# One head's columns in the neighbourhood's value product, and an output product in three short passes

## The chip, the cores and the metric

The kernel runs on one core of a Trainium2 chip. The metric is the device time of one launch in microseconds (us), the median of several runs.

## What is computed

Two transformer layers over x of shape (2, 48, 48, 512), each `x = x + attention(groupnorm(x))`, in fp32. Cut to what matters here:

```python
# layer 0: 8 heads of 32 columns see a 7 x 7 neighbourhood, 8 heads of 32 columns see all 2304 positions
qkv = x @ W_qkv + b_qkv
attn = softmax(q * scale . k_neighbours + bias)      # per position, 49 keys
x_na = attn . v_neighbours                           # the value product of the neighbourhood
out = concatenate([x_na, x_self], -1) @ W_proj + b_proj   # the output product of layer 0
# layer 1: 8 heads of 64 columns, causal in one axis, relative biases
y = softmax(scores + bias) @ v
out = y @ Wo                                         # the output product of layer 1
x = x + out
```

## The kernel before, in words

One core works through two batches b. For each, `run_phases` (L474) calls the stages in the same order on every engine: load, norm, neighbourhood attention in two groups of four heads (`na`), full attention in two groups (`selfa`), output product (`outp`), then norm, four groups of causal attention and `outp` again for layer 1, and `final`, which transposes the sum back. Each engine runs its own instruction list in order; semaphores join them, and a stage ends with a barrier (`phase_end`, L468). All data of a batch lies on chip in transposed form (channels on partitions) as XN, 4 x 2304 columns.

**Neighbourhood attention.** A group has 4 heads of 18 tiles of 128 query positions, each with 3 or 4 blocks of 88 keys (`NA_TILES`, L230: per third of the width 3, 4, 4, 4, 4, 3). Heads are taken in pairs. For tile n, PE makes the scores (L939), DVE adds a bias table that POOL has built (L1534 from L1768) and takes the row's maximum, ACT takes the exponential in place in Pb (L1299), PE transposes the blocks (L962), ACT copies them to PT (L1292), PE multiplies them with the values, and DVE divides by the row sum (L1519, L1522). PE's list runs scores(n + 3), transposes(n), value product(n - 1). The value product, `pv` (L942), loads a block of PT as the stationary operand, 128 columns wide, and streams Vb: for each block all 128 columns, those of the four heads of the group, of which DVE then uses the 32 of the head in hand. Both operands are plain F32, and the trace shows each such matmul as two records, each with a weight load of its own. F32R operands (a type with fewer bits, which the kernel otherwise splits into a high and a low part) show one.

**Output stage** (`outp`: SP L815, PE L1165, ACT L1367, DVE L1636). The 2304 positions are 6 chunks of 384 columns. For chunk c PE transposes three tiles of YT into two PSUM banks TP (L1175; the wait at L1173 asks that the bank's last tile has been copied), ACT copies each to yT, half c % 2 (layer 1 in one instruction, L1388; layer 0 in four with the value bias, L1385), and PE multiplies (`products`, L1183): 4 output blocks m, each 4 F32 matmuls into one of four PSUM banks of SC. PE's list is transposes(c), products(c - 1). DVE adds the product and the residual `res` into XN: in layer 1 one instruction (L1669), in layer 0 six of 64 columns which also add `bproj` (L1656), followed in odd chunks by six `bn_stats` (L1665) for the next norm. SP loads `res` into two slots ahead (L824; the slot is free when tile n - 2 has been added) and in layer 0 stores the new x (L832). POOL has nothing in this stage. The matmul helper `mm` has one line, so all its instructions stand under L852.

Of the kernel before, what the change touches and what calls it, by code (L numbers as in the profile page):

```python
# [32 lines left out]
F32 = mybir.dt.float32  # L33
F32R = mybir.dt.float32r
# [7 lines left out]
C = 512  # L42
# [210 lines left out]
def build(nc, a):  # L253
    ctx = ExitStack()
    with ctx:
# [16 lines left out]
        def dram(name, shape):  # L272
# [29 lines left out]
                    [("yT", [P, 2, KC, CH], F32), ("res", [P, 2, CH], F32), ("xs", [P, NT, C], F32),  # L302
                     ("sk", [P, 4, T], F32R), ("gt", [P, 8, RUNP], F32)])
# [6 lines left out]
        yT, res, xs, sk, gt = o["yT"], o["res"], o["xs"], o["sk"], o["gt"]  # L310
# [39 lines left out]
        OV_NA = [OV[:, 0:P], SC[:, 4 * 512:4 * 512 + P]]  # L350
# [97 lines left out]
        s_oy = sem("s_oy")  # L448
        s_om = sem("s_om")
# [95 lines left out]
        def fetch(eng, b):  # L545

            for part in range(3):
                w = NT // 3
                src = a["x"][b, part * w * P:(part + 1) * w * P, :].rearrange("(t p) c -> p t c", p=P)
                eng.dma_start(xs[:, part * w:(part + 1) * w, :], src).then_inc(s_x[part], 16)  # L550
# [299 lines left out]
        def _(pe):  # L850
# [14 lines left out]
            def load(b):  # L865
                if b == 0:
                    pe.wait_ge(s_id, 32)
                for t in range(NT):
                    if t % (NT // 3) == 0:
                        pe.wait_ge(s_x[t // (NT // 3)], b * 16 + 16)  # L870

                    pe.wait_ge(s_xe, b * NT + (CREDIT + t - 1))
                    for k in range(KC):
                        last = nc.tensor.transpose(TP[:, t % 2, k * P:(k + 1) * P],
                                                   xs[:, t, k * P:(k + 1) * P], ident[:, :])
                    last.then_inc(s_xt, 1)
# [43 lines left out]
            def na(b, g):  # L920
# [5 lines left out]
                for hp in range(H0 // 2):  # L926
# [238 lines left out]
            def outp(b, layer):  # L1165
                n0 = b * (2 * NCH) + layer * NCH
                pe.wait_ge(s_wo, b * 32 + 16 * (layer + 1))
                for c in range(NCH):

                    for t in range(3):  # L1170
                        n = 3 * c + t
                        if n >= 2:
                            pe.wait_ge(s_oy, n0 * 3 + (n - 1))  # L1173
                        for k in range(KC):
                            last = nc.tensor.transpose(TP[:, n % 2, k * P:(k + 1) * P],  # L1175
                                                       YT[:, n, k * P:(k + 1) * P],
                                                       ident[:, :])
                        last.then_inc(s_op, 1)
                    if c > 0:
                        products(b, layer, c - 1)  # L1180
                products(b, layer, NCH - 1)

            def products(b, layer, c):  # L1183
                n0 = b * (2 * NCH) + layer * NCH
                pe.wait_ge(s_oy, n0 * 3 + 3 * (c + 1))
                for m in range(KC):
                    n = c * KC + m
                    if n >= 4:
                        pe.wait_ge(s_oa, n0 * KC + (CREDIT + n - 3))
                    for k in range(KC):  # L1190
# [17 lines left out]
        def _(act):  # L1208
# [158 lines left out]
            def outp(b, layer):  # L1367
                n0 = b * (2 * NCH) + layer * NCH
                for c in range(NCH):
                    for t in range(3):  # L1370
# [6 lines left out]
                        dst = yT[:, c % 2, :, t * P:(t + 1) * P]  # L1377
                        if layer == 0:

                            for k in range(KC):  # L1380
                                d_, s_ = dst[:, k, :], src[:, k, :]
                                if k < G0:
                                    d_ = yT[:, c % 2, k, :].rearrange("p (r w c) -> p w r c", w=CW, c=QW)[:, t]
# [17 lines left out]
        def _(dve):  # L1401
# [105 lines left out]
            def na(b, g):  # L1507
# [3 lines left out]
                for hp in range(H0 // 2):  # L1511
# [3 lines left out]
                    def norm_out(n):  # L1515
# [7 lines left out]
                            YT[:, t, bass.ds(g * P + head, D0)], OV_NA[n % 2][:, bass.ds(head, D0)],  # L1523
# [112 lines left out]
            def outp(b, layer):  # L1636
                n0 = b * (2 * NCH * KC) + layer * NCH * KC
                for c in range(NCH):
                    for m in range(KC):
                        n = c * KC + m  # L1640
                        dve.wait_ge(s_om, n0 + (n + 1))
                        dve.wait_ge(s_or[n % 2], n0 * 8 + 16 * (n // 2 + 1))

                        src, add = SC[:, (n % 4) * 512:(n % 4) * 512 + CH], res[:, n % 2, :]
                        if layer == 0:

                            dst = XN[:, m, :].rearrange("p (a g t n) -> p g n a t", a=TG, g=NG1, t=8)
                            dst = dst[:, c // 2, 8 * (c % 2):8 * (c % 2) + 8]
                            src, add = (x.rearrange("p (n a t) -> p n a t", n=QR, t=8) for x in (src, add))
                        else:  # L1650

                            dst = XN[:, m, :].rearrange("p (g n a t) -> p a g t n", g=NG1, n=16, t=8)[:, c]
                            src, add = (x.rearrange("p (g t n) -> p g t n", g=NG1, t=8) for x in (src, add))
                        if layer == 0:
                            for x in range(TG):
                                ins = nc.vector.scalar_tensor_tensor(  # L1656
                                    out=dst[:, :, x], in0=src[:, :, x], scalar=bproj[:, m:m + 1],
                                    in1=add[:, :, x], op0=ALU.add, op1=ALU.add)
                            ins.then_inc(s_oa, 1)
                            if c % 2:  # L1660

                                dve.wait_ge(s_oa, n0 + (CREDIT + n + 1))
                                for x in range(TG):
                                    t = x * NG1 + c // 2
                                    ins = nc.vector.bn_stats(st1[:, m, t, :], XN[:, m, t * P:(t + 1) * P])  # L1665
                                if c == NCH - 1:
                                    ins.then_inc(s_bn, 1)
                        else:
                            nc.vector.tensor_tensor(dst, src, add, ALU.add).then_inc(s_oa, 1)  # L1669
# [184 lines left out]
```

## Time and profile before, and how to read them

| | |
|---|---|
| median of three runs | 4686.11 us (4680.96 to 4688.45) |
| profiled execution, its own time | 4679.08 us |
| span of its trace | 4676.4 us |
| PE busy in the span | 4261.2 us (91%) |
| PEld, DVE, ACT, POOL busy | 69%, 56%, 58%, 56% |
| granted clock of PE, mean share of full speed | 0.958 |

PE is the matmul engine, PEld its weight loads (they run beside matmuls), DVE, ACT and POOL the vector, scalar and general engines, SP the engine that issues the DMAs. A row of a timeline gives start, duration, engine, line, operation, written tile <- read tiles, shapes and xcount; several instructions of one form in a row are merged, and in brackets stands how long the engine had waited before, and for whom. A matmul's duration includes its way through the array, so matmuls overlap; the distance between starts says what one costs. A row of the windows gives the stretch, its length, busy us (count) of PE, PEld, DVE, ACT and POOL, the granted PE clock as a share of 2.4 GHz, the share of the DMA engines, and GB/s. A row of the groups gives count, busy us, mean ns of one, and idle time before.

### The profile page before, as it was taken

Reading aid. Unit: us, or ns where it says so; the run is one execution under the profiler, and the core shown is the slowest. Engines: PE = TensorE matmul, PEld = TensorE weight load, DVE = VectorE, ACT = ScalarE, POOL = GpSimd, SP = SyncE. Lnnn points to the kernel's source line nnn. Section 1 sums busy time; section 2 is a strip of 40 time slices with the busy share of each in tenths; the row PEclk is TensorE's granted clock in tenths of the full one; section 3 lists DMA queues with packets and bytes.
Section 4 is the critical chain, followed back from the end, with each engine's and each line's share of the span. In section 5 each row is a group of like instructions: output and inputs, shape, how many; then the busy total and the mean of one; then the engine's idle time right before and its main releaser. Section 6 shows DMA issues by size and latency. Waiting matters only on the chain.

```text
span 4676.4 us, 67611 instructions
## 1 busy us (share of the span) xinstructions
PE 4261.2 (91%) x22736; PEld 3241.6 (69%) x22736; DVE 2609.9 (56%) x6441; ACT 2695.8 (58%) x4575; POOL 2608.4 (56%) x2751
## 2 busy tenths in 40 slices
PE   5999999999987989889979999999999788989899
PEld 3877666666656777767659866666666476768686
DVE  3655777477554554545345657765775454646363
ACT  2755888578713545545336758875876154536372
POOL 1432888488804655646313438884886064738291
PEclk7999999999998989999989999999999899999999
DMA  5340000000042233232342400000000423232322
GB/s 189 75 100 15 18 18 9 18 18 18 9 119 86 80 86 90 72 105 57 107 148 58 90 18 18 19 6 19 19 17 28 133 69 103 57 102 63 103 62 95
DMA packets 188057, 294.21 MB, mean 63 GB/s; under 512 B 22660, under 2 KB 161890, under 8 KB 182314
## 3 DMA queue, kind: packets, MB, share of 16 engines
q1 hardware_dynamic: 185362, 285.17, 22.3%
q10 hardware_dynamic: 2352, 4.72, 0.3%
q8 instruction: 184, 3.01, 0.3%
q14 instruction: 159, 1.30, 0.1%
HBM read 163.41 MB, written 56.53 MB: 47 GB/s over the span
## 4 chain that ended last, share of the span: by engine, by line
PE 74%; DVE 8%; ACT 5%; POOL 5%; issue 3%; DMA 2%; SPq 2%; POOLq 0%; DVEq 0%; ACTq 0%
PE SC L852 38%; PE TP L852 18%; PE OV L852 13%; POOL QS L1778 4%; PE TP L962 3%; DVE YT L1571 2%; DVE cmax L1622 2%; ACT Pb L1323 2%; DVE cmax L1577 2%; ACT PHI L1328 2%; DMA q_d<-QLc 1%; PE TP L1175 1%; DVE un L1566 0%; PE TP L1098 0%; PE SC L1098 0%
## 5 line engine op out<-in xcount | busy, mean ns | idle before, releaser
L1778 POOL TENSOR_TENSOR QS<-Pb,PHI 128x384 fp32r<-128x384 f32 x1344 | 1318.8, 1011 | 413.0 <-ACT PHI L1328 412.0
L1791 POOL TENSOR_TENSOR QLc<-Pb,QHc 128x384 fp32r<-128x384 f32 x1008 | 998.5, 1016 | 761.2 <-ACT QHc L1359 745.8
L1323 ACT ACTIVATE Pb<-SC 128x768 f32<-128x768 f32 x864 | 701.5, 812 | 313.7 <-PE SC L852 302.4
L1357 ACT ACTIVATE Pb<-SC 128x768 f32<-128x768 f32 (+1 forms) x528 | 414.1, 784 | 352.5 <-PE SC L852 351.5
L1328 ACT ACTIVATE PHI<-SC 128x768 fp32r<-128x768 f32 (+1 forms) x864 | 573.7, 664 | 0.0
L1577 DVE TENSOR_REDUCE cmax<-SC 128x1 f32<-128x512 f32 x732 | 459.5, 628 | 115.7 <-PE SC L852 115.4
L852 PE MATMUL SC<-XN,Wg 128*128 128x384 f32 x1536 | 503.6, 490 | 17.3 <-SPq L470 16.3
L1577 DVE TENSOR_REDUCE cmax<-TP 128x1 f32<-128x512 f32 x708 | 449.5, 635 | 110.3 <-PE TP L852 110.0
L852 PE MATMUL SC<-QS,KST 128*128 128x384 f32 x1728 | 506.7, 374 | 1.7 <-issue 1.7
L852 PE MATMUL SC<-KST,QS 96*128 96x512 f32 (+3 forms) x1020 | 432.6, 428 | 42.9 <-DVE cmax L1577 27.2
L852 PEld LDWEIGHTS SC<-XN,Wg 128*128 128x128 f32 x1536 | 292.7, 191 | 220.5 <-issue 23.0
L1359 ACT ACTIVATE QHc<-SC 128x768 fp32r<-128x768 f32 (+1 forms) x528 | 410.6, 778 | 0.0
L852 PEld LDWEIGHTS SC<-QS,KST 128*128 128x128 f32 x1728 | 323.7, 191 | 118.0 <-issue 40.7
L1622 DVE TENSOR_REDUCE cmax<-SC 128x1 f32<-128x512 f32 (+3 forms) x432 | 266.2, 616 | 240.5 <-PE SC L852 235.8
L1622 DVE TENSOR_REDUCE cmax<-TP 128x1 f32<-128x512 f32 (+3 forms) x432 | 272.6, 631 | 183.1 <-PE TP L852 177.4
L852 PE MATMUL SC<-QA,KA 128*128 128x384 f32 x1008 | 369.4, 366 | 0.0
L852 PE MATMUL SC<-QB,KB 113*128 113x384 f32 x1008 | 349.2, 346 | 0.0
L852 PE MATMUL TP<-KST,QS 96*128 96x512 f32 x708 | 309.4, 437 | 22.8 <-DVE cmax L1577 18.7
L852 PE MATMUL SC<-KB,QM 113*128 113x512 f32 (+3 forms) x592 | 180.8, 350 | 133.6 <-issue 59.3
L852 PEld LDWEIGHTS SC<-KST,QS 96*128 96x128 f32 (+1 forms) x1020 | 195.4, 193 | 114.9 <-DVE cmax L1577 78.0
L852 PE MATMUL TP<-QHc,V 128*65 128x384 f32 x1008 | 263.7, 343 | 5.8 <-POOL QLc L1791 5.6
L852 PE MATMUL OV<-QHc,V 128*65 128x384 f32 x1008 | 264.3, 343 | 0.3 <-POOL QLc L1791 0.3
(165 smaller groups left out, 8197.3 us busy)
## 6 DMA issues: line engine op xcount, KB each, us to landing
QM<-q_d SPq DMA_DIRECT2D x96, 288.0 KB, 3.8
QB<-q_d SPq DMA_DIRECT2D x96, 288.0 KB, 3.7
res<-res_d SPq DMA_DIRECT2D x96, 192.0 KB, 2.4
KB<-KA SPq DMA_DIRECT2D x96, 192.0 KB, 3.9
QA<-q_d SPq DMA_DIRECT2D x192, 96.0 KB, 2.6
KST<-KH SPq DMA_DIRECT2D x48, 288.0 KB, 4.2
QB<-anx_d SPq DMA_DIRECT2D x96, 144.0 KB, 5.6
Wg<-in_wgrp SPq DMA_DIRECT2D x17, 768.0 KB, 4.2
```

Source lines behind the costliest of these rows:

```text
L852: return nc.tensor.matmul(*args, skip_group_check=True, **kw)
L962: last = nc.tensor.transpose(TP[0:BAND, n % 2, k * P:(k + 1) * P], Pb[:, (n % 4) * 512 + k * BAND:(n % 4) * 512 + (k + 1) * BAND], ident[: ...
L1175: last = nc.tensor.transpose(TP[:, n % 2, k * P:(k + 1) * P], YT[:, n, k * P:(k + 1) * P], ident[:, :])
L1323: nc.scalar.activation(dst.rearrange("p (k n) -> p k n", k=2), ST[:, n % 2, :, 0:CH], ACT.Exp).then_inc(f_ex, 1)
L1328: nc.scalar.activation(dst.rearrange("p (k n) -> p k n", k=w), ST[:, n % 2, 0:w, 0:CH], ACT.Exp).then_inc(f_eh, 1)
L1357: nc.scalar.activation(Pb[:, o:o + w * CH].rearrange("p (k n) -> p k n", k=w), ST[:, n % 2, 0:w, 0:CH], ACT.Exp).then_inc(c_ex, 1)
L1359: nc.scalar.activation(PHI1[:, n % 3, 0:w * CH].rearrange("p (k n) -> p k n", k=w), ST[:, n % 2, 0:w, 0:CH], ACT.Exp).then_inc(c_eh, 1)
L1571: nc.vector.tensor_tensor(YT[:, c * UT:(c + 1) * UT, bass.ds((G0 + g) * P + j * D0, D0)], un.ap(), scale, ALU.mult).then_inc(f_nr, 1)
L1577: nc.vector.tensor_reduce(cmax[:, m + c:m + c + 1], bank[:, 0:SELF_CHUNKS[c][1]], AX.X, ALU.max).then_inc(f_cm, 1)
L1622: nc.vector.tensor_reduce(cmax[:, m + k:m + k + 1], bank[:, 0:w], AX.X, ALU.max)\
L1778: nc.gpsimd.tensor_tensor(PLO[:, n % 3, k * CH:(k + 1) * CH], Pb[:, o:o + CH], PHI[:, n % 3, k * CH:(k + 1) * CH].bitcast(F32), ALU.subtract)\
L1791: nc.gpsimd.tensor_tensor(PLO1[:, n % 3, k * CH:(k + 1) * CH], Pb[:, o:o + CH], PHI1[:, n % 3, k * CH:(k + 1) * CH].bitcast(F32), ALU.subt ...
```

## The change

In the neighbourhood's value product only the 32 columns of the head in hand are streamed and written. In the output stage yT and Wo are each split into a high and a low part in F32R, and an F32 matmul is replaced by three F32R ones: high x high, high x low, low x high. ACT makes the high parts, DVE the low ones. The wait for Wo goes from PE to ACT, and PE waits for DVE's low parts. In layer 0 the bias `bproj` is added on ACT to the loaded residual, and DVE's six instructions for a tile become one. The buffer for x is split in two, so that the new tiles can lie beside the second. Cut to what matters:

```diff
-        OV_NA = [OV[:, 0:P], SC[:, 4 * 512:4 * 512 + P]]
+        OV_NA = [OV[:, 0:D0], SC[:, 4 * 512:4 * 512 + D0]]
...
+                        head = hp * (2 * D0) + (n // NT) * D0
                         for k in range(nb):
                             last = mm(OV_NA[n % 2], PT[0:BAND, n % 2, k * P:(k + 1) * P],
-                                      Vb[0:BAND, cw * NB + lo + k, :],
+                                      Vb[0:BAND, cw * NB + lo + k, head:head + D0],
                                       start=(k == 0), stop=(k == nb - 1))
...
-                pe.wait_ge(s_wo, b * 32 + 16 * (layer + 1))
...
                         if n >= 2:
-                            pe.wait_ge(s_oy, n0 * 3 + (n - 1))
+                            pe.wait_ge(s_ol, n0 * 3 + (n - 1))
...
-                pe.wait_ge(s_oy, n0 * 3 + 3 * (c + 1))
+                pe.wait_ge(s_ol, n0 * 3 + 3 * (c + 1))
                 for m in range(KC):
                     n = c * KC + m
+                    if c == 0:
+                        pe.wait_ge(s_wl, (b * 2 + layer) * KC + (m + 1))
...
                     for k in range(KC):
-                        last = mm(SC[:, (n % 4) * 512:(n % 4) * 512 + CH], Wo[:, k, m * P:(m + 1) * P],
-                                  yT[:, c % 2, k, :], start=(k == 0), stop=(k == KC - 1))
+                        w = slice(m * P, (m + 1) * P)
+                        mm(bank, WoH[:, k, w], yH[:, c % 2, k, :], start=(k == 0), stop=False)
+                        mm(bank, WoH[:, k, w], yL[:, c % 2, k, :], start=False, stop=False)
+                        last = mm(bank, WoL[:, k, w], yH[:, c % 2, k, :], start=False, stop=(k == KC - 1))
...
+                    if c == 0:
+                        act.wait_ge(s_wo, b * 32 + 16 * (layer + 1))
+                        for m in range(KC):
+                            w = slice(m * P, (m + 1) * P)
+                            nc.scalar.activation(WoH[:, :, w], Wo[:, :, w], ACT.Copy).then_inc(s_wh, 1)
+                    for m in range(KC if c and layer == 0 else 0):
+
+                        n = (c - 1) * KC + m
+                        act.wait_ge(s_or[n % 2], n0 * KC * 8 + 16 * (n // 2 + 1))
+                        nc.scalar.activation(res[:, n % 2, :], res[:, n % 2, :], ACT.Identity,
+                                             bias=bproj[:, m:m + 1]).then_inc(s_ob, 1)
...
+                def lows(c):
+
+                    for t in range(3):
+                        n = 3 * c + t
+                        dve.wait_ge(s_oy, n0 // KC * 3 + (n + 1))
...
+                        if layer:
+                            nc.vector.tensor_tensor(lo, src, hi.bitcast(F32), ALU.subtract).then_inc(s_ol, 1)
+                            continue
+                        for k in range(KC):
...
+                            ins = nc.vector.scalar_tensor_tensor(
+                                out=l_, in0=s_, scalar=bqkv[:, k, 2:3], in1=h_.bitcast(F32),
+                                op0=ALU.add, op1=ALU.subtract)
+                        ins.then_inc(s_ol, 1)
...
                         if layer == 0:
 
+                            dve.wait_ge(s_ob, b * (NCH * KC) + (n + 1))
...
-                        if layer == 0:
-                            for x in range(TG):
-                                ins = nc.vector.scalar_tensor_tensor(
-                                    out=dst[:, :, x], in0=src[:, :, x], scalar=bproj[:, m:m + 1],
-                                    in1=add[:, :, x], op0=ALU.add, op1=ALU.add)
-                            ins.then_inc(s_oa, 1)
...
+                        nc.vector.tensor_tensor(dst, src, add, ALU.add).then_inc(s_oa, 1)
...
+                lows(0)
+                for m in range(KC):
+                    w = slice(m * P, (m + 1) * P)
+                    dve.wait_ge(s_wh, (b * 2 + layer) * KC + (m + 1))
+                    nc.vector.tensor_tensor(WoL[:, :, w], Wo[:, :, w], WoH[:, :, w].bitcast(F32), ALU.subtract)\
+                        .then_inc(s_wl, 1)
+                for c in range(1, NCH + 1):
+                    if c < NCH:
+                        lows(c)
+                    tiles(c - 1)
```

## Rows read from the trace of the kernel before

**Rows 1.** Windows by stage: neighbourhood attention, first batch, first group of heads.

```profile
122.50:234.40 111.90, 103.82 (x864) 100.84 (x864) 74.60 (x364) 86.00 (x220) 54.00 (x74) 0.95 0.35 78
```

**Rows 2.** Timeline, neighbourhood attention, 202 to 206 us: start, us, engine, line, operation.

```profile
202.15 0.59 ACT L1299 ACTIVATE Pb<-Pb,nmax 128x352 f32<-128x352 f32 x1 [0.15 <-DVE nmax L1540]
...
203.32 0.59 ACT L1299 ACTIVATE Pb<-Pb,nmax 128x352 f32<-128x352 f32 x1
...
204.64 0.37 PE L852 MATMUL SC<-KST,QS 128*128 128x264 f32 x1
...
205.18 0.97 PEld L852 LDWEIGHTS OV<-Vb,PT 88*128 88x128 f32 x8
205.29 1.06 PE L852 MATMUL OV<-Vb,PT 88*128 88x128 f32 x8
...
206.10 0.41 PE L852 MATMUL SC<-KST,QS 128*128 128x352 f32 x1
```

**Rows 3.** Timeline of PE, then of PEld, in layer 1's attention.

```profile
1584.60 0.34 PE L852 MATMUL SC<-QB,KB 113*128 113x384 f32 x1
...
1585.13 0.51 PE L852 MATMUL TP<-QHc,V 128*65 128x384 f32 x2
...
1585.65 0.45 PE L852 MATMUL SC<-KB,QM 113*128 113x128 f32 x3
...
1586.75 0.41 PEld L852 LDWEIGHTS SC<-KB,QM 113*128 113x128 f32 x3 [0.16 <-DVE cmax L1622]
```

**Rows 4.** Timeline of PE in layer 1's attention, three transposes of 65 columns.

```profile
1701.35 0.35 PE L1103 MATMUL SC<-ident,PT 65*128 65x65 f32 x3
```

**Rows 5.** Timeline, output stage of layer 1, second batch.

```profile
4583.53 4.66 PE L1175 MATMUL TP<-ident,YT 128*128 128x128 f32 x24 [0.80 <-POOLq L470]
...
4588.04 10.49 PE L852 MATMUL SC<-yT,Wo 128*128 128x384 f32 x32
...
4598.36 1.04 PE L1175 MATMUL TP<-ident,YT 128*128 128x128 f32 x8
...
4598.56 0.83 DVE L1669 TENSOR_TENSOR XN<-SC,res 128x384 f32<-128x384 f32 x1 [1.77 <-PE SC L852]
4598.99 1.09 ACT L1388 ACTIVATE yT<-TP 128x512 f32<-128x512 f32 x2 [10.16 <-PE TP L1175]
...
4600.14 2.10 PE L852 MATMUL SC<-yT,Wo 128*128 128x384 f32 x6
```

**Rows 6.** Timeline, output stage of layer 0, first batch: start and chunk boundaries.

```profile
1278.61 1.06 PE L1175 MATMUL TP<-ident,YT 128*128 128x128 f32 x8 [0.95 <-POOLq L470]
...
1284.76 11.46 PE L852 MATMUL SC<-yT,Wo 128*128 128x384 f32 x32
...
1322.00 3.21 ACT L1385 ACTIVATE yT<-TP,bqkv 128x128 f32<-128x128 f32 x12 [9.44 <-PE TP L1175]
...
1334.01 1.04 PE L1175 MATMUL TP<-ident,YT 128*128 128x128 f32 x8
...
1335.53 1.26 DVE L1665 BATCH_NORM_STATS2 PT<-XN 128x6 f32<-128x128 f32 x6
...
1336.34 1.13 PE L852 MATMUL SC<-yT,Wo 128*128 128x384 f32 x3
```

**Rows 7.** Low parts on DVE: timeline (query), groups of instructions (values).

```profile
103.53 0.87 DVE L1486 SCALAR_TENSOR_TENSOR QL<-SC,bsel,QH 128x128 fp32r<-128x128 f32 x3 [0.72 <-ACT QS L1268]
...
L1505 DVE TENSOR_TENSOR V<-TP,V 128x512 fp32r<-128x512 f32 x16 | 11.1, 692 | 60.3 <-ACT V L1282 60.3
```

**Rows 8.** DMA issues, 1336 to 1358 us: count, KB, median us to landing.

```profile
res_d<-XN SPq DMA_DIRECT2D x4, 384.0 KB, 3.2
res<-res_d SPq DMA_DIRECT2D x6, 192.0 KB, 2.3
```

**Rows 9.** Windows: start of layer 0's output stage; final stage of transposes.

```profile
1282.00:1285.00 3.00, 2.80 (x12) 2.08 (x12) 0.00 (x0) 2.83 (x11) 0.00 (x0) 0.50 0.00 0
...
2353.00:2356.00 3.00, 2.66 (x18) 1.71 (x18) 1.38 (x2) 1.23 (x3) 0.00 (x0) 1.00 0.92 339
```

More of the change, by code:

```diff
@@ L301, in build @@
                      ("QM", [P, 2, NG1, CH], F32R), ("V1", [P, NT, H1, 2 * V1W], F32R)],
-                    [("yT", [P, 2, KC, CH], F32), ("res", [P, 2, CH], F32), ("xs", [P, NT, C], F32),
-                     ("sk", [P, 4, T], F32R), ("gt", [P, 8, RUNP], F32)])
+                    [("xs0", [P, NT, C], F32), ("sk", [P, 4, T], F32R), ("gt", [P, 8, RUNP], F32)],
+                    [("xs1", [P, NT, C], F32), ("yH", [P, 2, KC, CH], F32R), ("yL", [P, 2, KC, CH], F32R),
+                     ("res", [P, 2, CH], F32), ("WoH", [P, KC, C], F32R), ("WoL", [P, KC, C], F32R)])
         QH, QL, KH, KL, KST, QS = o["QH"], o["QL"], o["KH"], o["KL"], o["KST"], o["QS"]
@@ L309, in build @@
         PHI1, PLO1 = (x[:, :].rearrange("p (s n) -> p s n", s=3) for x in (QHc, QLc))
-        yT, res, xs, sk, gt = o["yT"], o["res"], o["xs"], o["sk"], o["gt"]
+        xs, sk, gt = [o["xs0"], o["xs1"]], o["sk"], o["gt"]
+        yH, yL, res, WoH, WoL = o["yH"], o["yL"], o["res"], o["WoH"], o["WoL"]
         YF = YT[:, :, :].rearrange("p t c -> p (t c)")
@@ L448, in build @@
         s_oy = sem("s_oy")
+        s_ol = sem("s_ol")
+        s_ob = sem("s_ob")
+        s_wh = sem("s_wh")
+        s_wl = sem("s_wl")
         s_om = sem("s_om")
@@ L1368, in outp @@
                 n0 = b * (2 * NCH) + layer * NCH
-                for c in range(NCH):
-                    for t in range(3):
+                for c in range(NCH + 1):
+                    for t in range(3 if c < NCH else 0):
                         n = 3 * c + t
@@ L1637, in outp, with tiles @@
                 n0 = b * (2 * NCH * KC) + layer * NCH * KC
-                for c in range(NCH):
+                def lows(c):
+                    for t in range(3):
+                        n = 3 * c + t
+                        dve.wait_ge(s_oy, n0 // KC * 3 + (n + 1))
+                        src = TP[:, n % 2, :].rearrange("p (k n) -> p k n", k=KC)
+                        part = slice(t * P, (t + 1) * P)
+                        hi, lo = yH[:, c % 2, :, part], yL[:, c % 2, :, part]
+                        if layer:
+                            nc.vector.tensor_tensor(lo, src, hi.bitcast(F32), ALU.subtract).then_inc(s_ol, 1)
+                            continue
+                        for k in range(KC):
+                            l_, s_, h_ = lo[:, k, :], src[:, k, :], hi[:, k, :]
+                            if k < G0:
+                                l_, h_ = (y[:, c % 2, k, :].rearrange("p (r w c) -> p w r c", w=CW, c=QW)[:, t]
+                                          for y in (yL, yH))
+                                s_ = s_.rearrange("p (r c) -> p r c", c=QW)
+                            ins = nc.vector.scalar_tensor_tensor(
+                                out=l_, in0=s_, scalar=bqkv[:, k, 2:3], in1=h_.bitcast(F32),
+                                op0=ALU.add, op1=ALU.subtract)
+                        ins.then_inc(s_ol, 1)
+                def tiles(c):
                     for m in range(KC):
@@ L1650, in outp @@
                         else:
+                            dve.wait_ge(s_or[n % 2], n0 * 8 + 16 * (n // 2 + 1))
                             dst = XN[:, m, :].rearrange("p (g n a t) -> p a g t n", g=NG1, n=16, t=8)[:, c]
                             src, add = (x.rearrange("p (g t n) -> p g t n", g=NG1, t=8) for x in (src, add))
-                        if layer == 0:
+                        nc.vector.tensor_tensor(dst, src, add, ALU.add).then_inc(s_oa, 1)
+                        if layer == 0 and c % 2:
+                            dve.wait_ge(s_oa, n0 + (CREDIT + n + 1))
                             for x in range(TG):
-                                ins = nc.vector.scalar_tensor_tensor(
-                                    out=dst[:, :, x], in0=src[:, :, x], scalar=bproj[:, m:m + 1],
-                                    in1=add[:, :, x], op0=ALU.add, op1=ALU.add)
-                            ins.then_inc(s_oa, 1)
-                            if c % 2:
-                                dve.wait_ge(s_oa, n0 + (CREDIT + n + 1))
-                                for x in range(TG):
[L1664 to L1669, printed above, removed]
+                                t = x * NG1 + c // 2
+                                ins = nc.vector.bn_stats(st1[:, m, t, :], XN[:, m, t * P:(t + 1) * P])
+                            if c == NCH - 1:
+                                ins.then_inc(s_bn, 1)
+                lows(0)
[8 more added lines that the diff above has]
+                    tiles(c - 1)
             def final(b):
```

12 lines of the change are left out of this document (6 added, 6 removed).

## The prediction

> **What bounds the kernel now.** I read the windows by stage first, then the timeline inside the two stages that the change touches, then the groups of instructions for prices. In the neighbourhood attention PE is busy 103.8 of 111.9 us, in each of four such stretches [rows 1]. The reader is to see in the timeline that a tile with four blocks takes 1.46 us from one scores matmul to the next (204.64 to 206.10), and that 0.97 us of it are eight weight loads and 1.06 us the eight matmul records beside them [rows 2]. PE and its weight loads are both full there, and it matters which of the two would bind alone. ACT, when nothing holds it, needs 1.17 us from one exponential to the next (202.15 to 203.32) [rows 2]. In the output stage of layer 1 the 32 records of a chunk start at 4588.04, the next transposes at 4598.36, the next products at 4600.14: 10.32 us of products and a gap of 1.78 [rows 5]. In layer 0 the gap is 2.33 (1334.01 to 1336.34) [rows 6]. PE is the bound, and in the gap it waits for ACT's copy.
>
> **The value product.** It keeps all of its weight loads: 4 groups x 4 heads x (4 x 4 + 2 x 3) x 3 thirds = 1056 blocks, two records each, 2112 loads of 128 columns. Only the streamed columns fall, from 128 to 32. What does a load cost where the matmul beside it is short? Three loads of 128 columns take 0.41 us and eight take 0.97, so five more cost 0.56, or 0.112 each [rows 2, 3]. The three were loaded for F32R matmuls that stream 128 columns in one record; these three take 0.45 us [rows 3], with a step of about 0.11 although a record of theirs has half the work of one of the value product. So the load sets the step, the value product's too, and streaming a quarter of the columns leaves 8 x 0.112 = 0.9 us per tile as it is. I take **0 us**. Bounds: if the load alone ran at 0.107, the step would gain 0.005 x 8 x 192 four-block tiles = 7 us; if it ran at 0.115, it would lose 5. The last matmul of a tile ends some tens of ns sooner; DVE divides four tiles later, so nothing waits for that. The other end of the range is a rival below.
>
> **The output product on PE.** 48 F32R records replace 32 of F32. Four starts of F32R matmuls with 384 columns stand at 1584.60 to 1585.13, three steps of 0.177 [rows 3]. 48 x 0.177 = 8.5 us against 10.32: 1.83 us less per chunk, 11.0 per stage of six chunks, 44 in the four stages. That is the gain; the rest gives most of it back.
>
> **The gap, layer 1.** The third tile of transposes waits for a TP bank, now until DVE has made the low part (s_ol) where ACT's copy was enough (s_oy). From the first transposes (0): ACT's copy starts at 0.63 and lasts 0.60 (4598.99, two in 1.09) [rows 5]. DVE has added the last tile by 1.03 (4598.56 plus 0.83) [rows 5], so it is free. The low part of 512 columns costs 0.69, by the values' low part [rows 7]: 1.28 to 1.97. Then the third transposes, with some 0.55 until products, as today: products at 2.55 against 1.78. Four of these gaps per stage (chunks 2 to 5 are transposed between products) cost 4 x 0.77 = **3.1 us**.
>
> **The gap, layer 0.** ACT's four copies take 3.21 / 3 = 1.07 [rows 6], ending at 1.79. DVE needs four instructions of 128 columns: three take 0.87, a single one some 0.35, so a step is 0.26 and four take 1.13 [rows 7]. After an even chunk DVE is free: low part 1.83 to 2.96, products at 3.5. After an odd one DVE first adds the tile and takes six bn_stats, 1.26 us [rows 6], and the bias comes a little late (below): products at about 4.3. Two gaps of each, 15.6 against 4 x 2.33 = 9.3: **6.3 us** more. The one instruction in place of six (0.83 [rows 5] for about 1.29) is what keeps DVE from being later still; at the end of the stage it saves 0.4.
>
> **The bias on ACT and SP's queue.** ACT waits for the residual's DMA (s_or), and behind that wait stand the copies of the next chunk. SP's order stays: a load goes out when tile n - 2 is added, stores stand between in odd chunks. From one tile to the next but one: add 0.83, landing 2.3 [rows 8], bias 0.6 (a 512-column copy's price [rows 5], an upper end), add of the next; with about 0.3 of semaphores 4.1 us. Two products take 24 x 0.177 = 4.25. It just fits, so I take 0.25 us at odd chunks and nothing else; the cover is 0.15 us thin, and a landing at the stores' 3.2 [rows 8] is a rival. POOL has no work in the stage.
>
> **The start of a stage.** ACT's wait for Wo costs nothing: its DMA was issued in the stage of the norm, with a whole attention between (L630); with that cover gone it would be one landing, 3.2 us by the stores [rows 8]. New are four ACT copies and four DVE subtractions of 512 columns for WoH and WoL. ACT's stand ahead of its copies of chunk 1, so low parts, TP bank and products of chunk 0 wait for them in a row. Layer 1: copy and low part of tile 0 end at 2.0, transposes and copy of tile 2 at 3.35, four WoH copies of 0.6 to 0.7 at 6.2, the copy of tile 3 at 6.8, its low part (after the last WoL at 6.9) at 7.65, last transposes at 8.2. Today 4583.53 to 4588.04, 4.5 us [rows 5]: **3.7 us** more. Layer 0 by the same steps with 1.1 us for each copy and low part: about 10.75 against 6.15 (1278.61 to 1284.76) [rows 6]: **4.6 us** more. Lower end, if the WoH copies overlapped to 0.5 each: 0.8 less in each.
>
> **The clock.** At layer 0's start PE, after some us of waits, has a granted clock of 0.50 of full speed, 1.2 GHz [rows 9], and the first 32 records take 11.46 us for 10.49 [rows 5, 6], a loss of 1.0. With about 6 us of PE mostly waiting ahead of the products the clock should be low for longer, so more of the first chunk runs at 1.2 GHz. Between nothing and a whole chunk (8.5) I take 1.2 us more in layer 0 and 2.0 in layer 1, nearest to the row that shows it.
>
> **The sum.** Layer 1, per stage: -11.0 + 3.1 + 3.7 + 2.0 = -2.2. Layer 0: -11.0 + 6.3 + 4.6 + 1.2 - 0.4 = +0.7. Two of each: -3.0 us, value product 0. The profiled execution would go from 4679.1 to 4676.1; it stood 7 us under the median, so I put the median at 4686.1 - 3.0, about **4683 us**. A measurement of this kernel can tell some 0.2%, 9.4 us, from no change; this is inside. With the bounds of the value product (-7, +5) and of the starts and clock the case itself runs from 4673 to 4695.
>
> **Rivals.**
> *The load does not bind (faster).* Three transposes of 65 columns, which load 128 too, take 0.35 us [rows 4] where the three of rows 3 took 0.45: a step of some 0.06. If plain loads did the same beside short matmuls, the value product would lose 0.4 us per tile and ACT's 1.17 would bind: 0.29 x 192 = 56 us, 4627; half of it, 4655. Against it stands that the three plain loads were not faster than 0.11. 10%. The Trainium skill, TensorE: Matmul & The Clock Gate, section Back-to-back issue gap, gives about 81 ns per matmul with its load at 128 streamed columns in a real kernel; by that the eight would take 0.65 us and the tile 0.24 less, an estimate of 46 us gained. The rows show 0.11 for it here.
>
> *The gaps stay (faster).* If the low parts fall beside other work, so that PE's gaps are those of today, 2 x 3.1 + 2 x 6.3 = 18.8 us come back: 4664. For it: nothing else queues on DVE at that moment in layer 1. Against: the wait is in PE's list, and ACT and DVE read the same bank one after the other. 20%.
>
> *The residual comes late (slower).* The cycle of two tiles in layer 0 has 0.15 us to spare. If landings rise to the stores' 3.2 us [rows 8], each pair is 0.8 late, decided from a landing of some 2.5 on; with ACT's copies of the next chunk queued behind the bias, and the low parts behind DVE's late tile, some 1.5 us per chunk in 12 chunks, 18 us: net +15, 4701. For it: loads and stores then share a shorter stage. 16%.
>
> *The clock falls in the neighbourhood attention (slower).* With a quarter of the value product's columns the transposes become the largest part of what PE streams there. If the grant were 1.2 GHz, PE's 104 us in four stretches would double: about +400, 5080. Against it: a stretch of transposes alone, 18 in 3 us, keeps a grant of 1.00, 2.4 GHz [rows 9], and the changed tile streams no less than that. 4%. The Trainium skill, same page, section Part 4: PE-mode transpose, says that the full clock does not engage for transposes, by which this rival would be the likeliest. The 1.00 of rows 9 speaks against that here.
>
> **How the numbers follow.** Forecast 50%, rivals 10, 20, 16 and 4. The forecast's own range touches both bounds, with 2 of its 50 as faster and none to speak of as slower. Faster: 10 + 20 + 2 = 32%; slower: 16 + 4 = 20%; same 48%. The range reaches from half of the first rival, 4655, to the third at 4701 with its landing a little worse, 4704; outside lie the rest of the first rival, the last, and the tails.
>
> **What would show it.** Right: the value product's records keep steps of 0.11 and the stretch its 112 us; chunk periods of 11.0 (layer 1) and about 12.4 (layer 0) with products of 8.5; the first products 3.7 to 4.6 us later in their stage, PE waiting for DVE's low parts. Wrong: a neighbourhood stretch more than 2 us from 112, gaps under 2 or over 5 us, F32R steps away from 0.177, or DVE waiting for ACT's bias in most tiles of layer 0.

## The result, and the profile after

The changed kernel takes **5031.39 us** (5030.29 to 5031.81) against 4687.28 in the same comparison (4680.96 to 4689.53): a ratio of 1.0736, 95% interval 1.0717 to 1.0755, 344 us slower. The span of its profiled execution is 5029.5 us, and PE's mean granted clock is 0.881 where it was 0.958.

The windows of the changed kernel, one inside each of the four neighbourhood stretches, say where the time is (columns as in [rows 1]):

```profile
127.00:317.00 190.00, 186.64 (x860) 179.03 (x860) 72.81 (x358) 79.59 (x216) 51.43 (x71) 0.50 0.20 44
370.00:568.00 198.00, 193.19 (x872) 182.89 (x873) 73.16 (x360) 79.59 (x216) 57.42 (x77) 0.50 0.20 44
2620.00:2817.00 197.00, 193.00 (x886) 184.85 (x887) 73.21 (x360) 79.59 (x216) 54.44 (x74) 0.50 0.20 44
2866.00:3064.00 198.00, 194.14 (x874) 183.41 (x875) 73.12 (x360) 79.83 (x218) 57.42 (x77) 0.50 0.20 44
```

The reader is to see the granted clock: 0.50, which is 1.2 GHz, over almost 200 us, four times. In [rows 1] the same work took 111.9 us at a mean of 0.95. DVE, ACT and POOL are as busy as before (73 and 74.6 us, 80 and 86, 51 to 57 and 54): nothing but PE became slower. The first output stage begins at 1447.47 us (below) and began at 1278.61 [rows 6]: 168.9 us for the two stretches ahead of it, 84.4 each. The second batch's two lose 85.6 each in the trace. Four of 84.4 are 338 of the 344 us.

The timeline of the changed kernel's PE, one tile of four blocks, answers to [rows 2]:

```profile
201.21 0.64 PE L858 MATMUL SC<-KST,QS 128*128 128x352 f32 x1
201.65 1.05 PE L969 MATMUL TP<-ident,Pb 128*88 128x128 f32 x4
202.49 1.75 PE L858 MATMUL SC<-Vb,PT 88*128 88x32 f32 x8
204.06 0.64 PE L858 MATMUL SC<-KST,QS 128*128 128x352 f32 x1
```

From one scores matmul to the next it is 2.85 us. Eight value products with 32 columns take 1.57 us from the first start to the next matmul; eight with 128 columns took 0.81 (205.29 to 206.10 [rows 2]). PE waits for nothing here, each of its steps is longer.

The timeline of the changed kernel's output stages, first the start of layer 0's, then layer 1's of the second batch, answers to [rows 5, 6]:

```profile
1447.47 1.06 PE L1181 MATMUL TP<-ident,YT 128*128 128x128 f32 x8 [0.94 <-POOLq L476]
...
1457.44 1.11 PE L1181 MATMUL TP<-ident,YT 128*128 128x128 f32 x4 [2.33 <-DVE yL L1678]
1458.20 0.67 PE L858 MATMUL SC<-yH,WoH 128*128 128x384 f32 x1
...
4939.84 1.06 PE L1181 MATMUL TP<-ident,YT 128*128 128x128 f32 x8 [0.80 <-POOLq L476]
...
4958.03 1.04 PE L1181 MATMUL TP<-ident,YT 128*128 128x128 f32 x8
4960.04 0.66 PE L1181 MATMUL TP<-ident,YT 128*128 128x128 f32 x4 [0.98 <-DVE yL L1670]
4968.86 1.03 PE L1181 MATMUL TP<-ident,YT 128*128 128x128 f32 x8
```

The wait moved to DVE's low part (yL), as the diff says. A chunk of layer 1 takes 10.83 us (4958.03 to 4968.86), 11.0 were predicted; layer 0's products begin 10.73 us after the first transposes, 10.75 were predicted.

### The profile page after: what moved, and what is told of

Its sections match the earlier page's. It is cut to its first block, busy times and chain, and to the rows that moved or that the text cites. A ratio compares the mean times of both kernels' runs of the same rounds, so it can differ in the third digit from the quotient of the medians.

```text
span 5029.5 us, 68403 instructions
## 1 busy us (share of the span) xinstructions
PE 4577.3 (91%) x23120; PEld 3636.4 (72%) x23120; DVE 2659.7 (53%) x6397; ACT 2716.2 (54%) x4639; POOL 2604.7 (52%) x2751
## 4 chain that ended last, share of the span: by engine, by line
PE 75%; DVE 8%; POOL 5%; ACT 5%; issue 3%; DMA 2%; SPq 2%; POOLq 0%; DVEq 0%; ACTq 0%
PE SC L858 38%; PE TP L858 16%; PE OV L858 14%; PE TP L969 4%; POOL QS L1828 4%; DVE YT L1593 2%; DVE cmax L1644 2%; ACT Pb L1334 2%; DVE cmax L1599 2%; ACT PHI L1339 1%; DMA q_d<-QLc 1%; PE TP L1181 0%; DMA res<-res_d 0%; DVE un L1588 0%; PE TP L1105 0%
## 5 line engine op out<-in xcount | busy, mean ns | idle before, releaser
L858 PE MATMUL SC<-KST,QS 96*128 96x512 f32 (+3 forms) x1020 | 487.5, 483 | 42.7 <-DVE cmax L1599 27.2
L1303 ACT ACTIVATE PT<-TP 88x512 f32<-88x512 f32 (+1 forms) x288 | 160.3, 556 | 408.6 <-PE TP L969 407.7
L1818 POOL TENSOR_TENSOR tab<-tmpt,colm 128x264 f32<-128x264 f32 x144 | 112.5, 781 | 441.6 <-DVE cmax L1556 438.3
L858 PEld LDWEIGHTS SC<-KST,QS 96*128 96x128 f32 (+1 forms) x1020 | 232.8, 230 | 114.6 <-DVE cmax L1599 77.7
```

Source lines behind the costliest of these rows:

```text
L858: return nc.tensor.matmul(*args, skip_group_check=True, **kw)
L1303: nc.scalar.activation(PT[0:BAND, n % 2, 0:nb * P], TP[0:BAND, n % 2, 0:nb * P], ACT.Copy).then_inc(n_ev, 1)
L1818: nc.gpsimd.tensor_tensor(tab[:, k % TAB_RING, 0:nr, :], tmpt[:, 0:nr, 0:BW], cols, ALU.add).then_inc(n_tab, 1)
```

## The experiments

No kernel below leaves work out; some add idle matmuls, whose operands lie on chip anyway and whose results nobody reads. The theories are those that each expectation names: a letter holds only there, and in the last two S is the theory that the clock's level is the whole loss. Experiments 3, 4 and 6 are single runs. The run of the kernel before beside them is 4681.14 us (first four), 4680.08 (next four) and 4683.15 (last two).

**1. The value product alone.** The kernel before, with 32 columns and nothing else; DVE's division reads the product at its new place.

```diff
-        OV_NA = [OV[:, 0:P], SC[:, 4 * 512:4 * 512 + P]]
+        OV_NA = [OV[:, 0:D0], SC[:, 4 * 512:4 * 512 + D0]]
...
-                                      Vb[0:BAND, cw * NB + lo + k, :],
+                                      Vb[0:BAND, cw * NB + lo + k, head:head + D0],
...
```

> The kernel before with the value product's 32 columns alone, the output product as before. Theory C (the clock: with 32 columns PE is granted 1.2 GHz all through the four neighbourhood stretches, 196 us each for 112): 4687 + 4 x 86 = 5030 us, granted clock about 0.5 in each stretch. Theory S (a short matmul with a weight load of its own costs more by itself): also about 5030, but the loss would show at a full clock. Theory O (the output stage's new splits cause the loss): 4687, unchanged.

5022.47 us (5019.19 to 5024.87), ratio 1.0730 (1.0713 to 1.0746), with a granted clock of 0.50 from 127 to 317 us, and likewise in the other three stretches. So 341 of the 344 us come with the narrow value product alone.

**2. The output product alone.** The changed kernel, with the value product set back to 128 columns.

> The kernel after with the value product back at 128 columns, so the output product's change alone. Theories C and S: the neighbourhood stretches go back to 112 us and the total is that of the output stages alone, 4680 to 4692 us (by the trace of after: some 2 to 6 us more in each of layer 0's, some 4 less in each of layer 1's). Theory O: about 5030.

4689.11 us, ratio 1.0015 (1.0006 to 1.0023): 8.0 us slower, where the prediction had 3.0 us gained. From an output stage's first transposes to PE's first instruction of the next stage, the trace of this run against that of the kernel before has +5.9 and +5.3 us in layer 0, +1.0 and -4.0 in layer 1; together 8.3. The total lies in the expected range, one stage of layer 1 does not gain the 4 us that were expected of it. Its timeline at two chunk boundaries of layer 0, and the windows of the gap after the first of them, of the products' beginning and of their rest, then of the stage:

```profile
1299.39 1.04 PE L1180 MATMUL TP<-ident,YT 128*128 128x128 f32 x8
1302.39 0.66 PE L1180 MATMUL TP<-ident,YT 128*128 128x128 f32 x4 [1.96 <-DVE yL L1677]
1302.80 0.42 PE L858 MATMUL SC<-yH,WoH 128*128 128x384 f32 x1
...
1304.26 0.52 PE L858 MATMUL SC<-yH,WoH 128*128 128x384 f32 x1
1304.58 0.52 PE L858 MATMUL SC<-yL,WoH 128*128 128x384 f32 x1
...
1312.78 1.04 PE L1180 MATMUL TP<-ident,YT 128*128 128x128 f32 x8
1316.19 0.66 PE L1180 MATMUL TP<-ident,YT 128*128 128x128 f32 x4 [2.38 <-DVE yL L1677]
1316.61 0.42 PE L858 MATMUL SC<-yH,WoH 128*128 128x384 f32 x1
```

```profile
1299.40:1302.80 3.40, 1.44 (x14) 1.20 (x12) 2.41 (x8) 2.18 (x8) 0.00 (x0) 1.00 0.42 115
1303.70:1307.10 3.40, 3.40 (x13) 3.40 (x12) 1.81 (x5) 1.53 (x5) 0.00 (x0) 0.53 0.00 0
1307.10:1312.70 5.60, 5.60 (x34) 5.60 (x33) 5.22 (x20) 1.04 (x2) 0.00 (x0) 1.00 0.72 202
...
1289.00:1363.00 74.00, 64.56 (x338) 63.24 (x336) 46.89 (x142) 27.81 (x76) 0.00 (x0) 0.88 0.39 112
```

The gaps are 3.41 and 3.83 us. In the gap the grant is still 1.00; just behind it, while PE is full, it is 0.53, with a step of 0.32 us in place of 0.17. From the last transposes to the next chunk's it takes 10.39 us (1302.39 to 1312.78); in layer 1 of the changed kernel, without such a fall, 8.82 (4960.04 to 4968.86 above). The difference of 1.57 us comes back at four boundaries of the stage. Behind the old kernel's gaps of 2.33 us the grant did not fall.

The Trainium skill, TensorE: Matmul & The Clock Gate, section HAM oscillation — how this bites in real kernels, describes a loop that waits in every step and so begins every step's matmuls at the low clock. The 0.53 behind this gap, in which PE waits 1.96 us, agrees in kind; by that, each of the four boundaries would lose time, and the trace shows such a fall at all four.

In layer 1 the stage of the first batch gains nothing, and a residual comes late in it once. DVE waits 1.88 us for it before it adds the first chunk's last two tiles, and chunk 2's low parts stand behind that add in its list:

```profile
2299.40 1.45 DVE L1699 TENSOR_TENSOR XN<-SC,res 128x384 f32<-128x384 f32 x2 [1.88 <-DMA res<-res_d]
...
2301.43 1.11 PE L1180 MATMUL TP<-ident,YT 128*128 128x128 f32 x4 [3.86 <-DVE yL L1669]
```

PE waits 3.86 us there, where the other boundaries of this layer cost 0.98, and the grant falls to 0.50 behind it. In the kernel before DVE waits for the same loads, 1.92 us at 2291.97 and 1.80 at 2295.37, and PE waits 0.26 us for them.

**3. Half the columns.** The changed kernel with the 64 columns of a pair of heads.

```diff
-        OV_NA = [OV[:, 0:D0], SC[:, 4 * 512:4 * 512 + D0]]
+        OV_NA = [OV[:, 0:2 * D0], SC[:, 4 * 512:4 * 512 + 2 * D0]]
...
-                                      Vb[0:BAND, cw * NB + lo + k, head:head + D0],
+                                      Vb[0:BAND, cw * NB + lo + k, head:head + 2 * D0],
```

> The kernel after with 64 columns (those of the two heads of a pair) in the value product. Theory C: two outcomes only, the stretch at a granted clock of about 0.95 and 112 us (total as with 128 columns, some 4687), or at about 0.5 and close to 200 us (total some 5030 to 5060). Theory S: a full clock and a stretch in between, or no shorter than with 32 columns by less than a few us.

4977.91 us, one run, none of the totals expected. Windows of its first stretch on either side of 245 us, and of its second:

```profile
127.00:244.00 117.00, 113.45 (x520) 108.22 (x520) 45.36 (x222) 49.82 (x136) 36.44 (x50) 0.50 0.33 72
247.00:272.00 25.00, 25.00 (x220) 24.65 (x218) 18.24 (x91) 20.77 (x55) 12.91 (x18) 1.00 0.01 2
335.00:530.00 195.00, 191.34 (x869) 181.91 (x870) 73.17 (x360) 79.60 (x216) 54.59 (x75) 0.50 0.20 44
```

The same loop ran at 0.50 for 117 us and then, with no wait between, at 1.00 to the end of the stretch. The fourth stretch did the same near its end, the second and third never. So the loop can stay at either level.

**4. Idle matmuls in each tile.** The changed kernel, with two idle F32R matmuls of 384 columns ahead of each tile's value product.

```diff
+                        if base + n < FILL:
+                            for _ in range(2):
+                                mm(FB[n % 2], QH[:, 0:P], KH[:, 0:CH], start=True, stop=True)
...
                         pe.wait_ge(n_nr, m0 + (CREDIT + n - 1))
+                        fill(n, m0 - n0)
```

> The kernel after (32 columns) with two more F32R matmuls of 384 columns per tile on PE, which write unused columns of the value product's PSUM bank; they are work that nobody reads. Theory C: if they bring the grant back to 1.00, the tile takes 1.46 + 2 x 0.18 = 1.8 us, a stretch some 140 us instead of 196, the total some 4800, less than 5031 with work added. Theory S: a stretch longer by 72 x 0.35 = 25 us or more, 221 us, total above 5130, at whatever clock.

5162.78 us, one run. Windows of its third stretch, on either side of 2833 us:

```profile
2709.00:2832.00 123.00, 119.65 (x514) 115.32 (x515) 39.32 (x192) 42.46 (x116) 31.73 (x44) 0.50 0.30 67
2836.00:2880.00 44.00, 44.00 (x359) 43.49 (x357) 25.34 (x126) 29.03 (x77) 18.50 (x26) 1.00 0.01 1
```

The filling did not bring the clock back: three stretches stayed at 0.50, the third rose part of the way in. So theory C's condition, a grant of 1.00, was hardly met. The total lies where theory S put it, but tells nothing between the theories, since the idle work itself costs twice as much at 1.2 GHz.

**5. A warm start.** The changed kernel, with idle F32R matmuls (24, and 32 behind the first three scores) at the start of each stretch, where PE otherwise waits 3.9 us. BURST is 32, and `burst(n)` issues n times `mm(OV[:, 0:CH], KH[:, 0:P], KH[:, 0:CH], start=True, stop=True)`.

```diff
+                burst(24)
                 pe.wait_ge(s_lo, (group_index("na", b, g) + 1) * (2 * NCH))
...
+                    if hp == 0:
+                        burst(BURST)
```

> The kernel after (32 columns) with idle F32R matmuls of 384 columns on PE at the start of each neighbourhood stretch only: 24 while PE waits for its operands and 32 after the first scores, nobody reads them. From the 64-column run, where two stretches rose to the full clock halfway and stayed there to their end. Theory H (the changed loop holds whichever level it has): the stretches begin at 2.4 GHz and keep it, 112 to 120 us each, total 4690 to 4730. Theory C in its plain form (32 columns are too little to hold 2.4 GHz): the grant falls again within the stretch, about 190 us each, total 5000 or more. Beside it, the step of the narrow value product at a full clock: 0.11 us if the weight load binds, 0.06 if not.

4860.26 us, ratio 1.0384 (1.0367 to 1.0401), half of the loss, and between the totals of both theories. Windows of the halves of the first two stretches, and the timeline between the halves of the first:

```profile
122.00:182.00 60.00, 59.42 (x488) 58.21 (x487) 38.47 (x188) 43.54 (x112) 32.95 (x46) 1.00 0.54 120
183.00:273.00 90.00, 90.00 (x418) 86.62 (x417) 34.04 (x170) 38.90 (x106) 20.23 (x28) 0.50 0.06 14
327.00:386.00 59.00, 57.81 (x480) 56.35 (x479) 38.57 (x190) 42.61 (x113) 33.78 (x47) 1.00 0.58 128
388.00:478.00 90.00, 89.89 (x412) 86.00 (x412) 33.14 (x166) 36.43 (x98) 20.49 (x28) 0.50 0.03 8
```

```profile
180.54 0.89 PE L859 MATMUL SC<-KST,QS 128*128 128x264 f32 x4
182.46 0.87 PE L981 MATMUL TP<-ident,Pb 128*88 128x128 f32 x3 [1.03 <-ACT Pb L1322]
```

The changed loop does hold 2.4 GHz, for a whole pair of heads. Between the pairs PE waits 1.03 us for the first exponential. In that wait or within 2.2 us behind it the clock falls to 0.50 and stays there to the end of the stretch, in all four stretches.

**6. The same warm start with 64 columns.**

> The 64-column kernel with the same idle matmuls at the start of each stretch. Theory H: all four stretches at 2.4 GHz, 112 to 118 us, total 4690 to 4720. Theory C plain: as the 64-column run, 4978, with some stretches falling to 1.2 GHz.

4679.55 us, one run, against 4977.91, also one run, without the bursts: 298 us for 56 idle matmuls a stretch. The window of its first stretch (the other three have 1.00 too), and its wait between the pairs:

```profile
125.00:230.00 105.00, 103.79 (x883) 101.71 (x882) 71.91 (x354) 81.94 (x215) 53.22 (x73) 1.00 0.38 83
```

```profile
182.64 0.53 PE L981 MATMUL TP<-ident,Pb 128*88 128x128 f32 x3 [1.05 <-ACT Pb L1322]
```

The same wait, 1.05 us, with 64 columns on both sides, costs nothing: the grant stays 1.00.

**7 and 8. The output product with its gaps filled, and a warm start with it.** Experiment 2's kernel, where PE does two of the four products ahead of the third tile's transposes, ACT and DVE take their work in the same order, and POOL splits Wo; then the same with experiment 5's bursts.

```diff
+                        if c and t == 2:
+                            products(b, layer, c - 1, range(2))
...
-                        products(b, layer, c - 1)
+                        products(b, layer, c - 1, range(2, KC))
...
```

> The split output product with 128 columns in the value product, reordered: PE does the third transposes of a chunk after two of its four products, DVE and ACT in step with that, and POOL splits Wo beside the first chunks instead of ACT and DVE. If the gaps and the start are what ate the gain of the split: chunk periods of some 10 us in both layers and a start no more than 1 us later than before, 6 to 9 us less in each of the four stages than in the split alone, 4650 to 4665 in all. If the split is held by something else (the residual's loads, DVE): no more than 10 us less than the split alone, 4680.

> The reordered split with 128 columns, and the idle matmuls at the start of each neighbourhood stretch. The stretches of the kernel before begin with 10 us at 1.2 GHz; if PE is what they wait for there, each gains 2 to 5 us, 8 to 20 us less than the run without them; if they wait for ACT and DVE there, or the idle matmuls come in the way, no gain.

4643.78 us, ratio 0.9922 (0.9907 to 0.9936), and 4635.90, ratio 0.9902 (0.9887 to 0.9917). The first is 6 us below the range expected: layer 0's stages are 15.3 and 14.4 us shorter than experiment 2's, where 6 to 9 were expected, layer 1's 9.1 and 6.7. The bursts gave 7.9 us, just short of the 8 to 20 expected. Experiment 7's timeline at a chunk boundary of layer 0, transposes alone, and the stage's window:

```profile
1289.35 0.60 PE L1182 MATMUL TP<-ident,YT 128*128 128x128 f32 x4
...
1293.98 1.04 PE L1182 MATMUL TP<-ident,YT 128*128 128x128 f32 x8
...
1299.02 0.60 PE L1182 MATMUL TP<-ident,YT 128*128 128x128 f32 x4
```

```profile
1283.00:1343.00 60.00, 58.33 (x343) 57.39 (x341) 44.61 (x138) 27.98 (x79) 1.12 (x1) 0.96 0.46 129
```

A chunk takes 9.67 us (1289.35 to 1299.02), where experiment 2 took 13.39 (1299.39 to 1312.78). The stage's grant is 0.96 where experiment 2 had 0.88: with most of the waits the falls behind them are gone too. Waits and falls together are what had eaten the gain on PE; no run takes away one without the other.

**9. The wait between the pairs filled as well.** Experiment 5 with 32 columns, and six idle matmuls there.

```diff
                     if hp == 0:
                         burst(BURST)
+                    else:
+                        pe.wait_ge(n_nr, m0 + CREDIT)
+                        burst(6)
```

> The changed kernel with 32 columns, the idle F32R matmuls at the start of each neighbourhood stretch (24 and 32), and six more between the two head pairs of a stretch, where TensorE otherwise sits idle for 1.03 us and where the run with bursts at the start alone lost its clock for the rest of each stretch (granted clock 1.00 to 181 us, 0.50 from there on). The six matmuls multiply tiles that nobody needs into a bank that nobody reads then. Theory S (the loss is the clock's level and nothing else; at full clock a value product of 32 columns steps at the same 0.101 us as one of 64 or 128): granted clock above 0.95 in all four stretches, each of about 110 to 113 us, total about 4680, 4670 to 4690, as with 64 columns and the same bursts (4679.55). Rival N (32 columns can't hold the clock through the second head pair; the stall only happened to stand there): the clock falls again within the second half of the stretches, total 4760 to 4870. Rival W (at full clock the narrow product is quicker, so that the change's step is worth something after all): total below 4665.

4684.09 us (4678.94 to 4689.57), ratio 1.0001 (0.9991 to 1.0011). Its windows in the four stretches, and its timeline around the six matmuls and in a later tile:

```profile
125.00:230.00 105.00, 104.94 (x889) 102.83 (x888) 71.93 (x354) 81.61 (x215) 53.03 (x73) 1.00 0.38 83
285.00:390.00 105.00, 104.81 (x894) 102.59 (x892) 72.86 (x359) 82.10 (x216) 51.53 (x70) 1.00 0.36 79
2446.00:2551.00 105.00, 104.95 (x885) 102.83 (x884) 71.52 (x354) 81.02 (x214) 53.95 (x74) 1.00 0.38 83
2606.00:2711.00 105.00, 104.92 (x893) 102.81 (x891) 72.28 (x356) 82.00 (x216) 52.45 (x72) 1.00 0.37 81
```

```profile
181.29 1.34 PE L859 MATMUL OV<-KH 128*128 128x384 f32 x6
...
206.03 0.98 PE L859 MATMUL OV<-Vb,PT 88*128 88x32 f32 x8
206.84 0.41 PE L859 MATMUL SC<-KST,QS 128*128 128x352 f32 x1
```

Twenty-four idle matmuls in the whole program, six at each of four waits, took 176 us out (4860.26 to 4684.09). The 1.0001 also holds the split's loss (experiment 2, +8.0 us) and the bursts' gain (experiment 8 against 7, -7.9), which offset each other. Eight value products of 32 columns take 0.81 us here (206.03 to 206.84), to the hundredth what eight of 128 columns took (205.29 to 206.10 [rows 2]); eight of 64 took 0.81 in experiment 6 (206.18 to 206.99).

**10. The best version with 32 columns.** Experiment 8 with experiment 9's value product and its six matmuls.

> The best version so far (output product in three passes with its gaps filled, idle bursts at the start of the neighbourhood stretches, 128 columns: 4635.9) with the value product at 32 columns and six idle matmuls more between the two head pairs. Theory S: clock held, total equal to that of the best version within 0.2 per cent, 4627 to 4645. Rival W: below 4625, by 2112 value products that are each some 0.01 us quicker. Rival N: above 4700, the clock lost in the second halves.

4640.61 us, ratio 0.9913 (0.9899 to 0.9928), with experiment 8 inside that interval. The narrow product gains nothing that can be told, if the clock is held for it. The best version is experiment 8, with 128 columns.

In three of its stretches the clock is 1.00 throughout. In the fourth it fell between the pairs although PE was full, and came back some 3 us later, with no wait of PE before either. The six idle matmuls, then the windows of the low stretch and of the rest:

```profile
2636.15 2.04 PE L859 MATMUL OV<-KH 128*128 128x384 f32 x6
```

```profile
2636.50:2639.50 3.00, 3.00 (x13) 2.75 (x12) 2.21 (x10) 1.63 (x5) 1.47 (x2) 0.50 1.00 209
2640.00:2685.00 45.00, 45.00 (x395) 44.39 (x394) 32.31 (x161) 37.61 (x100) 19.84 (x27) 1.00 0.08 18
```

So filling the wait kept the clock in seven of the eight stretches of experiments 9 and 10, and in the eighth it was low for some 3 us and not for 90. Whether the six matmuls themselves brought it back was not tried.

## Why the prediction was wrong

**The value product, taken at 0 us, is the step that failed.** Its reason was right as far as it went: the streamed columns do not set the step, and experiment 9 shows the same 0.81 us for eight, at either width. (That is 0.101 us a step where the prediction read 0.112, with a bound of 0.107; as both widths have it, the term stays at 0. That the weight load is what sets it fits the rows, PEld being busy 102.83 of 105 us, but no run takes the load away.) But the step was reckoned at 2.4 GHz, and the prediction took the clock of the stretch as given. The stretch went to 1.2 GHz for all of its length, and the step to 1.57 / 8 = 0.196 us, the transposes to 0.84 / 4 = 0.21. Experiment 1 puts the term at 341 us; with the clock held, experiments 9 and 10 put it back to nothing that can be told, with the same 32 columns.

**The rival that came true was the one with 4%,** at +400 and 5080 us. It was set aside on [rows 9]: 18 transposes alone keep a grant of 1.00 over 3 us. Those rows show a clock that stays up. They do not show one that comes back, and the stretch needs it to come back: it starts behind PE's 3.9 us of waiting, and in the old kernel its first 10 us run at 0.50 before the clock rises. The old kernel's timeline at that start, then its windows of these 10 us and of the rest:

```profile
126.37 1.44 PE L852 MATMUL SC<-KST,QS 128*128 128x264 f32 x4 [3.89 <-issue]
```

```profile
126.40:136.30 9.90, 7.01 (x29) 6.04 (x30) 3.69 (x17) 4.37 (x12) 7.43 (x10) 0.50 1.01 205
137.00:230.00 93.00, 91.75 (x795) 89.90 (x794) 66.88 (x330) 76.09 (x198) 44.93 (x62) 1.00 0.31 70
```

The prediction read the mean of both, the 0.95 of [rows 1], without asking what had brought the clock up. With 32 columns nothing brought it up, in any of the eight stretches of the changed kernel and experiment 1. The price of +400 doubled all of PE's 104 us; 84 a stretch was measured.

The Trainium skill, TensorE: Matmul & The Clock Gate, section Part 4: PE-mode transpose, says that the full clock does not engage for transposes. The 0.50 of the changed stretches, where transposes are four of the thirteen matmul records of a tile of four blocks, agrees; the 1.00 in the same loop in experiments 5 and 9 does not. What the runs show lies between: this loop runs on for whole pairs of heads at the full clock that it is given (59 us and more in experiments 5 and 9), and from a cold start it did not rise in eight stretches. The one rise with 32 columns and no filling in the tiles is that of experiment 10, some 3 us after a fall and behind six idle matmuls.

**The output product: predicted -3.0 us, measured +8.0 in experiment 2.** Most of its terms held. The gap in layer 1 is 2.43 us, predicted 2.55: 2.01 to the last transposes (4958.03 to 4960.04) and four of them at 0.105, by the 0.42 of experiment 2's 1316.19 to 1316.61. In layer 0 it is 3.41 and 3.83, predicted 3.5 and 4.3. The start is 10.73 us, predicted 10.75. F32R steps at full clock are as predicted. What was mis-sized is the clock in layer 0: one loss of 1.2 us at the start was reckoned, and there is another 1.57 behind each of four gaps, 6.3 us a stage, 12.6 in the two. Less what the shorter gaps give back, that covers layer 0: +11.2 us measured in its two stages, +1.4 predicted. Layer 1 was predicted at -2.2 us a stage and came to +1.0, with the late residual, and -4.0. That its total, -3.0, lies near the -4.4 of the sum is luck: a late residual that was not reckoned stands against a gain larger than was reckoned. PE's waits for TP banks all end on DVE's low parts, as predicted.

**The other rivals.** "The load does not bind" is refuted by the equal 0.81 us. "The gaps stay" did not come by itself, but experiment 7, which makes it so by reordering, gains 36 us (4680.08 to 4643.78) where the prediction put 22 on it (4686 to 4664); that run goes further than the rival, as it leaves no gap at most boundaries (9.67 us a chunk) and moves the split of Wo to POOL. "The residual comes late" was laid in layer 0, where DVE waited for the bias once, 0.7 us, in the two stages of experiment 2; it came true once, in layer 1, at one boundary of the first batch (3.86 us of PE's waiting, above; 2.91 at the same place in the changed kernel). That is read from the traces; no run takes the late residual away.

**Still open.** What made the clock rise in the middle of a stretch in experiments 3 and 4, where PE's work is the same before and after, no run here shows. Nor does any run show what made it fall in experiment 10 with PE full, and it was not tried whether the old kernel, with 128 columns, would lose its clock at a longer wait between the pairs.

## What to carry to other kernels

Price a narrower matmul at both clocks: if the streamed columns do not set its step, it gains nothing at 2.4 GHz, and it can take the loop's clock with it. Read the grant of a stretch as a history: ask what brought it up after the last wait, and whether the change takes that away. Where work can't be made denser, a few idle matmuls in PE's waits can be worth far more than they cost, and so can real work that is moved into a gap.

## What the runs showed that was not expected

- One loop, two lasting levels. With 64 columns the same instructions ran at 0.50 for 117 us and at 1.00 behind it (experiment 3).
- One wait, two widths. Between the pairs the clock stays up with 64 columns (a wait of 1.05 us) and is lost for 90 us with 32 (1.03 us); with six idle matmuls in it the clock stayed up in seven of eight stretches and was low for some 3 us in the eighth (experiments 9 and 10).
- A fall can come behind the gap: the grant is 1.00 in it, where PE is busy for 1.44 us of 3.40, and 0.53 as PE takes up full work again (experiment 2). It can also come with no gap at all (experiment 10).
